# Cross-attention scores in four row tiles of the PE array

## What was changed

The 128 partitions are split in four groups of 32, two heads each. When the queries leave PSUM they are written twice, once with the odd heads zeroed and once with the even heads zeroed (`q_par`, by a scale per partition, with a bias masked alike). Each score matmul then contracts 32 partitions, with 256 moving columns (two heads), and the four row groups write four different banks: S0, S1, T1 and QB. A bank gets the two heads of its row group from each of the two chunks, so the order of the heads changes, and with it the rows of `wo2` and `bv`. All scores of a tile are issued ahead of the router's logits, once the keys, the queries, T1, S0, S1 and QB are free; for QB this is the copy `v_out`. The spreading activations are gone.

```diff
+QR = P // SG
...
+        s_bank = (S0, S1, T1, QB)
+
+        def head_of(g, i):
+
+            return HC * (i // 2) + 2 * g + i % 2
...
@@ tensor engine @@
                     if n == 1 and tQ is not None:
                         pe.wait_ge(v_out, tQ + 1)
+                    if n == 1 and tD is not None:
+                        pe.wait_ge(exp_done[3], tD + 1)
...
-                def scores(g):
+                def scores():
                     if tB is None:
                         return
-                    if g == 0:
-                        pe.wait_ge(kT_out, tB + 1)
-                        if tC is None:
-                            pe.wait_ge(r1_done, tB + 1)
-                        else:
-                            pe.wait_ge(hidT_out[1], tC + 1)
-                    elif g == 1 and tD is not None:
+                    pe.wait_ge(kT_out, tB + 1)
+                    pe.wait_ge(q_out, tB + 1)
+                    if tC is None:
+                        pe.wait_ge(r1_done, tB + 1)
+                    else:
+                        pe.wait_ge(hidT_out[1], tC + 1)
+                        pe.wait_ge(hidT_out[0], tC + 1)
+                    if tD is not None:
                         pe.wait_ge(r2_done, tD + 1)
-                    elif g >= 2:
-                        pe.wait_ge(exp_done[g - 2], tB + 1)
-                    c, h0 = g * GH // HC, g * GH % HC
-                    if c == 0:
-                        pe.wait_ge(q_spread, HC * tB + h0 + GH)
-                    nc.tensor.matmul((S0, S1)[g % 2][:], kT[:, c], q_blk[:, h0:h0 + GH, c, :],
-                                     start=True, stop=True).then_inc(scores_done[g], 1)
+                    if tP is not None:
+                        pe.wait_ge(v_out, tP + 1)
+                    elif tC is not None:
+                        pe.wait_ge(hid_done[1], tC + 1)
+                    for c in range(KC):
+                        for g in range(SG):
+                            r = slice(QR * g, QR * g + QR)
+                            ins = nc.tensor.matmul(s_bank[g][:, D * c:D * c + D], kT[r, c], q_par[r, :, c, :],
+                                                   start=True, stop=True)
+                            if c == KC - 1:
+                                ins.then_inc(scores_done[g], 1)
...
-                scores(0)
-                scores(1)
+                scores()
                 if tD is not None:
                     pe.wait_ge(x2T_hid, tD + 1)
...
-                scores(2)
-                scores(3)
                 values(0)
...
@@ scalar engine @@
-                    nc.scalar.activation(flat(ex[:, GH * g:GH * g + GH]), (S0, S1)[g % 2][:], ACT.Exp,
+                    nc.scalar.activation(flat(ex[:, GH * g:GH * g + GH]), s_bank[g][:], ACT.Exp,
                                          scale=SCALE).then_inc(exp_done[g], 1)
...
-                    nc.scalar.activation(q_blk[:, h], qT[:], ACT.Identity, scale=h_mask[:, h:h + 1]).then_inc(q_spread, 1)
...
                     for c in range(KC):
-                        ins = nc.scalar.activation(qT[:, c], T1[:, P * c:P * c + P], ACT.Identity,
-                                                   bias=bq_sb[:, c:c + 1])
+                        for n in range(2):
+                            ins = nc.scalar.activation(q_par[:, n, c], T1[:, P * c:P * c + P], ACT.Identity,
+                                                       bias=bq_par[:, n, c:c + 1], scale=par[:, n:n + 1])
                     ins.then_inc(q_out, 1)
-                spread(0)
-                spread(1)
-                spread(2)
                 hidden_t(0)
                 hidden_t(1)
-                spread(3)
```

More of the change, by code:

```diff
@@ L123, in decoder_layer @@
         h_mask = sb("h_mask", [P, HC])
+        par = sb("par", [P, 2])
+        bq_par = sb("bq_par", [P, 2, KC])
         iota_i = sb("iota_i", [P, E], I32)
@@ L159, in decoder_layer @@
         x1T = sb("x1T", [P, KC, P])
-        qT = sb("qT", [P, KC, P])
-        q_blk = sb("q_blk", [P, HC, KC, P])
+        q_par = sb("q_par", [P, 2, KC, P])
         ex = sb("ex", [P, H, P])
@@ L225, in decoder_layer @@
         c_dve, c_rs, c_gam, c_att, c_top = (sem(n) for n in ("c_dve", "c_rs", "c_gam", "c_att", "c_top"))
+        c_par, c_bqp = sem("c_par"), sem("c_bqp")
         c_bvw, c_bvwo, c_bo, c_ident_r, c_bo_hi, c_bo_lo = (sem(n) for n in (
@@ L238, in decoder_layer @@
         y_done = sem("y_done")
-        xT_hid, qk_out, v_out, attnT_out, ctxnT_out, x1T_out, q_out, x2T_hid, q_spread = (sem(n) for n in (
-            "xT_hid", "qk_out", "v_out", "attnT_out", "ctxnT_out", "x1T_out", "q_out", "x2T_hid", "q_spread"))
+        xT_hid, qk_out, v_out, attnT_out, ctxnT_out, x1T_out, q_out, x2T_hid = (sem(n) for n in (
+            "xT_hid", "qk_out", "v_out", "attnT_out", "ctxnT_out", "x1T_out", "q_out", "x2T_hid"))
         th_done, upw_done, hidT_out = sems("th_done", 2), sems("upw_done", 2), sems("hidT_out", 2)
@@ L436, in values @@
                     for i in range(GH):
-                        ins = nc.tensor.matmul(U[CW * i:CW * i + VW, P * g:P * g + P], v2[:, GH * g + i],
+                        ins = nc.tensor.matmul(U[CW * i:CW * i + VW, P * g:P * g + P], v2[:, head_of(g, i)],
                                                ex[:, GH * g + i], start=True, stop=True, tile_position=(0, CW * i))
@@ L460, in step @@
                     if after(tB, 1):
-                        pe.wait_ge(exp_done[2], tB)
+                        pe.wait_ge(exp_done[0], tB)
                     for c in range(KC):
@@ L467, in step @@
                     pe.wait_ge(ctxn_done, tD + 1)
+                    pe.wait_ge(exp_done[2], tD + 1)
                     if tC is not None and after(tC, 1):
@@ L490, in step @@
                         pe.wait_ge(ctxnT_out, tD + 1)
+                    if after(tB, 1):
+                        pe.wait_ge(exp_done[2], tB)
                     for m in range(KC):
@@ L523, in step @@
                     ins.then_inc(qk_done, 1)
+                    if tC is None and tB is not None and after(tB, 1):
+                        pe.wait_ge(exp_done[3], tB)
                     for c in range(KC):
@@ L698, in step @@
                     if after(tB, 1):
-                        act.wait_ge(q_spread, HC * tB)
+                        for g in range(SG):
+                            act.wait_ge(scores_done[g], tB)
                     for c in range(KC):
-                        ins = nc.scalar.activation(qT[:, c], T1[:, P * c:P * c + P], ACT.Identity,
-                                                   bias=bq_sb[:, c:c + 1])
+                        for n in range(2):
+                            ins = nc.scalar.activation(q_par[:, n, c], T1[:, P * c:P * c + P], ACT.Identity,
+                                                       bias=bq_par[:, n, c:c + 1], scale=par[:, n:n + 1])
                     ins.then_inc(q_out, 1)
-                spread(0)
-                spread(1)
-                spread(2)
                 hidden_t(0)
                 hidden_t(1)
-                spread(3)
                 if tB is not None:
@@ L719, in step @@
                     copy(v2[:, :, 0:HD], U[:, D:2 * D].rearrange("p (h d) -> p h d", d=HD)).then_inc(v2_out, 1)
-                spread(4)
-                spread(5)
                 if tD is not None:
@@ L730, in step @@
                     nc.scalar.activation(x2[:], r2[:], ACT.Identity, bias=nmr2[:], scale=rstd2[:]).then_inc(x2_done, 1)
-                spread(6)
-                spread(7)
                 if tD is not None:
@@ L765, in _ @@
             copy(ident_r[:], ident[:]).then_inc(c_ident_r, 1)
-            act.wait_ge(c_mask, 1)
             for c in range(KC):
@@ L773, in _ @@
             step(*tiles(-1))
+            act.wait_ge(c_par, 1)
+            act.wait_ge(c_bqp, 1)
             act.wait_ge(l_gu, 16 * 2)
@@ L1147, in _ @@
             dve.wait_ge(l_cross, 16 * 4)
+            dve.wait_ge(c_mask, 1)
+            nc.vector.tensor_reduce(par[:], h_mask[:].rearrange("p (r n) -> p n r", n=2), AX, ALU.add
+                                    ).then_inc(c_par, 1)
+            dve.wait_ge(c_par, 1)
+            nc.vector.tensor_tensor(bq_par[:], par[:].unsqueeze(2).to_broadcast([P, 2, KC]),
+                                    bq_sb[:].unsqueeze(1).to_broadcast([P, 2, KC]), ALU.mult).then_inc(c_bqp, 1)
             nc.vector.tensor_copy(bv_wide[:], bv_sb[:].unsqueeze(2).to_broadcast([P, KC, P])).then_inc(c_bvw, 1)
@@ L1183, in rows, with by_group @@
         return w.reshape(KC, P, -1).transpose(1, 0, 2)
+    def by_group(w):
+        return w.reshape(2, SG, 2, HD, -1).transpose(1, 0, 2, 3, 4).reshape(D, -1)
     def transposed(a):
@@ L1200 @@
         "wo": rows(a["wo"].T), "wq2": rows(a["wq2"].T), "wk2": rows(a["wk2"].T), "wv2": rows(a["wv2"].T),
-        "wo2": rows(a["wo2"].T), "bq": a["bq"].reshape(KC, P).T, "bk": a["bk"].reshape(KC, P).T,
```

(3 more changed lines are left out.)

## The program it belongs to

```python
q = _nan_clean(proj(hs, Wq, bq, S))      # heads of 16 features
k = _nan_clean(proj(at, Wk, bk, T))
scores = jnp.einsum('bhsd,bhtd->bhst', q, k) / scale
...
probs = jax.nn.softmax(scores, axis=-1)
...
ctx = jnp.einsum('bhst,bhtd->bhsd', probs, v)
ctx = ctx.transpose(0, 2, 1, 3).reshape(B, S, H)
delta = _nan_clean(ctx @ Wo.T + bo)
```

## The kernel as it stood

| | before |
|---|---|
| time, median of 3 runs | 536.03 us (535.02 to 537.31) |
| span of the profiled execution | 532.7 us |
| DVE busy | 468.6 us (88%) |
| PE busy / weight loads | 422.3 us (79%) / 313.2 us (59%) |
| POOL busy | 374.3 us (70%) |
| ACT busy | 304.2 us (57%) |
| score matmuls, L427 | 128 records, 64.2 us, mean 626 ns |
| spreading activations, L632 | 128, 57.9 us, mean 506 ns |
| clips of the exponentials, L942 | 64, 64.4 us, mean 1024 ns |

### Profiler output for the unedited kernel

How to read it: one execution, slowest core, us unless ns; L and a number is a source line. 1 busy time by engine, 2 the same in 40 slices (tenths; PEclk the granted TensorE clock), 3 DMA queues, 4 the chain that set the end, 5 groups by cost and what they waited for, 6 DMA issues and landing times. The chain is left out here.

```text
span 532.7 us, 8951 instructions
## 1 busy us (share of the span) xinstructions
PE 422.3 (79%) x2372; PEld 313.2 (59%) x2372; DVE 468.6 (88%) x1018; ACT 304.2 (57%) x776; POOL 374.3 (70%) x336
## 2 busy tenths in 40 slices
PE   3332836998998989897889989698978898989985
PEld 2221515575766758474757667484747575758673
DVE  3999997899899999999999999999999999775462
ACT  3122624475574748575656748485756657667653
POOL 2885977959596968969596969789695969271010
PEclk9665769799798979899999989998999989999999
DMA  6610101010010001000000000010100000010000
GB/s 198 245 41 1 31 1 30 2 30 12 1 31 10 30 10 30 10 30 10 8 31 0 30 10 30 10 30 10 30 10 7 23 1 22 11 30 2 11 10 10
DMA packets 11827, 14.27 MB, mean 27 GB/s; under 512 B 2080, under 2 KB 10656, under 8 KB 11552
## 3 DMA queue, kind: packets, MB, share of 16 engines
q1 hardware_dynamic: 11808, 14.05, 8.3%
HBM read 11.95 MB, written 2.10 MB: 26 GB/s over the span
## 5 line engine op out<-in xcount | busy, mean ns | idle before, releaser
L816 POOL TENSOR_TENSOR qk_pr<-qk 128x512 f32<-128x512 f32 x119 | 158.9, 1361 | 12.5 <-ACT qk L585 12.5
L826 POOL TENSOR_TENSOR av_pr<-p_self,v_dt 128x512 f32<-128x512 f32 x122 | 160.5, 1333 | 0.0
L901 DVE TENSOR_REDUCE s_self<-qk_pr 128x32 f32<-128x512 f32 x128 | 85.0, 672 | 6.5 <-POOL qk_pr L816 3.2
L916 DVE TENSOR_REDUCE av_self<-av_pr 128x32 f32<-128x512 f32 x128 | 84.6, 673 | 1.4 <-POOL av_pr L826 1.2
L942 DVE TENSOR_SCALAR ex<-ex,ex_top 128x512 f32<-128x512 f32 x64 | 64.4, 1024 | 3.1 <-ACT ex L623 3.1
L841 POOL TENSOR_TENSOR rstd<-ve,neg_half 128x1 f32<-128x1 f32 x16 | 8.8, 551 | 82.9 <-DVE nm L1008 82.9
L427 PE MATMUL S<-q_blk,kT 128*128 128x512 f32 x128 | 64.2, 626 | 0.0
L408 PE MATMUL G<-wd_sb,hidT 128*128 128x256 f32 x256 | 58.2, 380 | 0.7 <-ACT hidT L585 0.7
L632 ACT ACTIVATE q_blk<-qT,h_mask 128x256 f32<-128x256 f32 x128 | 57.9, 506 | 0.5
L437 PE MATMUL U<-ex,v 128*17 128x128 f32 x512 | 24.5, 289 | 39.2 <-DVE ex L942 39.2
L408 PEld LDWEIGHTS G<-wd_sb,hidT 128*128 128x128 f32 x256 | 47.4, 190 | 7.3 <-ACT hidT L585 1.5
(11 more groups left out here) (170 smaller groups left out, 1172.9 us busy)
## 6 DMA issues: line engine op xcount, KB each, us to landing
xT_in<-xT_dram SPq DMA_DIRECT2D x16, 128.0 KB, 2.2
x_in<-x_dram SPq DMA_DIRECT2D x16, 128.0 KB, 2.3
ctxT_in<-ctxT_dram SPq DMA_DIRECT2D x16, 128.0 KB, 2.0
wgu_in<-wgu_dram SPq DMA_DIRECT2D x1, 2048.0 KB, 7.4
out_dram<-o_sb SPq DMA_DIRECT2D x16, 128.0 KB, 1.7
wd_sb<-wd_dram SPq DMA_DIRECT2D x1, 1024.0 KB, 9.4
wqkv_in<-wqkv_dram SPq DMA_DIRECT2D x2, 384.0 KB, 3.4
wo_sb<-wo_dram SPq DMA_DIRECT2D x2, 256.0 KB, 3.8
```

What stands on the lines that cost most here:

```text
L816: nc.gpsimd.tensor_tensor(*qk_factors(n), ALU.mult).then_inc(qk_prod, step_count(tQ, n, QK_HELP))
L826: nc.gpsimd.tensor_tensor(*av_factors(n), ALU.mult).then_inc(av_prod, step_count(tA, n, AV_HELP))
L901: nc.vector.tensor_reduce(s_self[:, PH * n:PH * n + PH], qk_pr[:, PH * n:PH * n + PH], AX, ALU.add).then_inc(qk_summed, 1)
L916: nc.vector.tensor_reduce(av_self[:, PH * n:PH * n + PH], av_pr[:, PH * n:PH * n + PH], AX, ALU.add).then_inc(av_summed, 1)
```

## On the chip

New time over old: 1.048, so slower.

The changed kernel takes 560.95 us (median; 557.91 to 563.02) against 535.52 us for the kernel before on the same chip (533.78 to 537.31): 1.048 times as long, 95% interval 1.043 to 1.053. The profiled execution has a span of 561.3 us against 532.7.

A forecast was written before the change was run, and what follows sets the result against it. The prediction took DVE to bound the steady middle: 536.0 us, plus 5.5 for 0.4 to 0.5 us net per step over some 12 steps, minus 1.5 at the end, gives 540 us, range 532 to 548.

The forecast's parts named there:

- the direction: Whole kernel: slower by over 0.5% had chance 0.50, within 0.5% 0.28, faster by over 0.5% 0.22.
- the new wait: Score stage in the middle: all scores wait for the copy of v, first clip at 274.1 to 274.4 instead of 273.62.
- the 1.5 us that it expected back at the end: Very end, where scores lie on the chain, one pair taking 1.72 us and a second after it: about 1.5 us back.
- DVE bounds the middle: Steady middle: DVE busy 86.82 of 90 us, PE 78.56; time removed from ACT and PE is time DVE does not wait for.
- the row tiles would overlap: Score matmuls: four row tiles overlap as the values' column tiles do, so all scores take about 1 to 1.8 us.
- 0.5 to 0.8 us of DVE idle: Ahead of the first clip, per step: DVE idles while scores and one exponential follow the copy of v.
- the second clip: Middle step: falls behind POOL's restart at 274.66; clips beside POOL take 1.43 us instead of 0.66, up to 0.8 us lost.
- 0.4 to 0.5 us net: Each middle step: net loss after the return, over some 12 steps, plus 5 to 6 us.
- a later DVE meets POOL less often afterwards: Behind the late clips in each step: should return about as much as the second clip's up to 0.8 us.
- PE pacing the loop through its matmuls into the clips: Rival, experts' matmuls: 1 us less before the last clips returns in half the steps, 530 us; faster by over 0.5% 0.22.

## Review

### Why the prediction was wrong

The prediction was 540 us (532 to 548), slower; it was 561 us. It had the direction and the new wait right. What it charged for that wait per step was a quarter of what the step lost, and the 1.5 us that it expected back at the end became a loss.

**What it had right.** It said that DVE bounds the middle, so that work taken from ACT and PE there is worth nothing. ACT's busy time fell from 304.2 to 263.2 us, and even with the waits put right and PE kept busy the kernel took 535.4 us, no less than before. It said that the row tiles would overlap and all scores take 1 to 1.8 us: 16 records took 1.14 us. It named the wait that the change brings in: one of the four banks, QB, is being emptied by ACT (the copy of v), and the change makes all scores wait for that copy, and with them the exponentials. The Trainium skill says on its page "TensorEngine Tiling (Array Packing)", in "Gotcha 1: PSUM Pressure", that different row tiles write to different PSUM banks. Here one of the four was not free in time: PE stood still for 1.33 us in the step shown until QB was copied.

**The main cause: everything stands behind the copy of v.** Shown from both sides. With that one wait added to the kernel before, and nothing else changed, it took 556.8 us against 535.4: 21.4 us more. With the changed kernel kept, but only the fourth group of scores left behind the wait and the router's logits moved ahead of it, it took 539.7 us instead of 561.0: 21.3 us less. Both halves matter. Where the first three groups were freed but the router stayed behind the fourth, the time was still 553.7 us, because DVE takes the router's maximum between the first and the second clip.

**Where the sum failed: the price of a late clip.** The prediction had 0.5 to 0.8 us of DVE idle and up to 0.8 us for the second clip, which falls beside POOL: at most 1.6 us per step. It then cut this to 0.4 to 0.5 us net, because "a later DVE meets POOL less often afterwards, which should return about as much". The traces show each term. The table has means over the same nine middle steps, in us; a step is counted from the start of DVE's `s_sub` (the subtraction of the maximum in the self-attention), and `r1` is DVE's sum that needs the output projection from PE.

| | `s_sub` to the end of the last clip | from there to `r1` | whole step |
|---|---|---|---|
| before | 8.82 | 7.43 (7.3 to 8.0) | 29.37 |
| before, with the wait added | 11.22 | 6.99 (6.5 to 8.0) | 31.33 |
| changed | 11.20 | 6.83 (6.5 to 8.0) | 31.14 |
| changed, PE filled all through the stage | 11.34 | 5.81 (5.8 in each) | 30.26 |
| changed, fourth group last | 8.81 | 7.78 (7.3 to 7.9) | 29.70 |
| the same, 8 filling matmuls | 8.86 | 7.28 (7.3 in each) | 29.25 |

The loss ahead of the last clip is 2.38 us, not at most 1.6: the first clip starts 1.05 us later, and not only the second clip falls beside POOL but the first as well (0.66 to 1.35 us and 0.48 to 1.15 us in the steps shown). That is the step that failed most. The return was real but smaller than counted: 0.60 us. So the step grew by 1.8 us, not by 0.45.

Why did so little come back? Behind the clips DVE did meet POOL less often: two small instructions, `r_two` and `w_half`, shrank from 1.16 and 1.21 us to 0.20 and 0.23, 1.9 us together. But PE works there through a chain of its own that begins with the last clip: values, gate matmuls, transposes, output projection. The two `r1` of the steps shown, before and after (start us, us, what, idle before it):

```profile
286.31 0.41 DVE L995 TENSOR_TENSOR r<-S,x_in 128x256 f32<-128x256 f32 x1
```

```profile
301.44 0.42 DVE L1000 TENSOR_TENSOR r<-S,x_in 128x256 f32<-128x256 f32 x1 [1.08 <-PE S L479]
```

Before, DVE was busy up to `r1`, and the projection had been ready since 285.41. After, DVE had finished and waited 1.08 us for it; in this step nothing came back at all (7.27 us before and 7.30 after), but it is one of the long ones. With PE filled all through the stage (granted clock 1.00 in the middle) DVE had no idle time ahead of `r1` in any of the nine steps, and 1.6 us came back instead of 0.6. So what returns is limited by PE's chain, and that by the clock. The kernel before with the wait added has the same limit (6.99 us), with all of its score work: its granted clock is low at that place too (0.75 from the last clip to `r1` in one middle step), as in the kernel before (0.78), where DVE hid it. In the middle the changed kernel is no slower than that one (31.14 against 31.33 us); most of what separates them lies at the end (see below). Whether filling matmuls would shorten the kernel before with the wait added was not tested.

**What it left out: PE's clock.** Shorter scores leave PE quiet earlier, and the granted clock stayed at its lower level (1.2 GHz) for about 10 us of the step shown instead of 3.5 us, right under that chain of PE. With the waits put right, 8 matmuls per step whose results nobody reads took the kernel from 539.7 to 535.4 us: 4.3 us. While the wait stood, filling brought 12.1 us (561.0 to 548.8), but that run also lifted the low stretch that the kernel before has. The Trainium skill's page "TensorE: Matmul & The Clock Gate", in "What's actually happening", says that the throttled state is the default and activity releases it. The rows of this case agree: granted 0.50 after 4 us in which PE was busy for 1.26, and 1.00 again after 4 us in which it was busy for all 4.00.

**The end of the kernel, a second step that failed.** The prediction expected 1.5 us back from shorter scores in the last score stage. From the first score to the last values the chain took 3.92 us after and 5.31 before, 1.4 us less, as expected. But the gate matmuls behind it now ran at the lower clock. The chain that ended last, after (start us, us, what):

```profile
523.22 0.42 PE S L441 x2
...
527.14 0.41 PE U L453 x8
...
528.91 0.43 PE G L367
...
535.75 0.69 DVE hid L938
```

and before:

```profile
500.39 0.41 PE U L437 x8
...
501.23 0.23 PE G L358
...
507.11 0.69 DVE hid L933
```

A gate matmul took 0.43 instead of 0.23 us, and from the values to `hid` it was 8.61 us instead of 6.72. The same happened in the two score stages ahead of it, where PE has no gap: from the last clip to `r1` they took 5.03 and 5.02 us before, at a granted clock of 1.00, and 7.59 and 6.33 us after, at 0.63 and 0.76. From the start of the last `s_sub` to the end it was 91.6 us instead of 87.1: 4.5 us lost where 1.5 us had been promised. None of these stages holds the wait for the copy of v, and the kernel before with only that wait added took 87.1 us there. With the fourth group last it took 90.2 us, with or without the 8 filling matmuls, which these stages don't have. So this loss comes with the shorter scores and not with the wait. That the clock carries it is read from these rows; no run filled PE in these stages.

Another path that the prediction named, PE pacing the loop through its matmuls into the clips (530 us), had a true core: PE does lie on the loop. But it lies there behind the clips, and removing score work ahead of them shortened nothing, since in the kernel before DVE stood idle ahead of all its clips for only 3.1 us in all.

### What to carry to other kernels

Before a matmul is spread over more PSUM banks, list who empties each bank and when: where all tiles are issued together, the last of them starts all of the work, and everything behind it in PE's order waits too. Give the bank that comes free last to the tile that is needed last, and put it behind whatever else PE has to do. When an engine that bounds the kernel is made late, its cheaper instructions afterwards bring time back only until it meets the next chain that starts from the same late point (here 0.6 of 2.4 us, and 1.6 with that chain at full clock). Check such a balance over several steps: the one step looked at first showed no return at all. And look at the clock also behind the place where work was removed.

### What the runs showed of the hardware

- Four row tiles of 32 partitions and 256 float32 columns cost no more than one: 16 records in 1.14 us, against 4 records of a single row group in 1.12 us, both at a granted clock of 1.00.
- Less work on PE can make PE slower: about 2.7 us of score matmuls fewer per tile (two pairs of 1.88 and 1.96 us before, 1.14 us after), and the gate matmuls behind them ran at a granted clock of 0.50 to 0.64. With the waits put right, 8 matmuls per step whose results are never read bought 4.3 us. In two late stages in which PE has no gap, the same stretch took 7.59 and 6.33 us at 0.63 and 0.76, against 5.03 and 5.02 us at 1.00.
- Idle time of the engine that waits does not name the cause: 16.3 us ahead of `r1` in the kernel before with one more wait, at a mean clock of 0.921, and 16.5 us in the changed kernel at 0.836.
